# Two orders inside one batch of cross-attention: weighted sum ahead of the next keys on TensorE, head sums ahead of the keys' low part on VectorE

**Profile.** How to read it: one execution, slowest core, us unless ns; L and a number is a source line. 1 busy time by engine, 2 the same in 40 slices (tenths; PEclk the granted TensorE clock), 3 DMA queues, 4 the chain that set the end, 5 groups by cost and what they waited for, 6 DMA issues and landing times. The chain is left out here.

```text
span 1975.7 us, 45354 instructions
## 1 busy us (share of the span) xinstructions
PE 1717.8 (87%) x12656; PEld 1463.9 (74%) x12657; DVE 1063.7 (54%) x2852; ACT 864.1 (44%) x2109; POOL 877.9 (44%) x1295
## 2 busy tenths in 40 slices
PE   6899999999999999955776761999999999999970
PEld 4788888888888888842444431888888888888860
DVE  6466666666666666634777684433333333333334
ACT  2566666666666666631333232222222232222220
POOL 1455555566665555533456554421304214213316
PEclk9999999999999999977776875999999999999995
DMA  4111111111111111233322212402022022002205
GB/s 152 49 52 54 54 54 54 54 54 54 54 54 53 52 54 54 70 86 49 42 47 61 48 37 75 155 29 90 27 90 93 29 90 90 27 29 69 72 27 159
DMA packets 100834, 125.80 MB, mean 64 GB/s; under 512 B 14224, under 2 KB 86336, under 8 KB 100800
## 3 DMA queue, kind: packets, MB, share of 16 engines
q1 hardware_dynamic: 87552, 82.92, 16.0%
q0 software_dynamic: 12672, 41.95, 6.3%
q10 hardware_dynamic: 576, 0.52, 0.1%
HBM read 92.31 MB, written 33.05 MB: 63 GB/s over the span
## 5 line engine op out<-in xcount | busy, mean ns | idle before, releaser
L386 POOL TENSOR_TENSOR ctxT_lo<-ctxT_all,ctxT_hi 128x512 fp32r<-128x512 f32 x128 | 166.7, 1303 | 319.1 <-ACT ctxT_hi L531 309.3
L546 ACT ACTIVATE pr<-rows,nmax 128x257 f32<-128x257 f32 x512 | 255.2, 500 | 74.8 <-DVE nmax L604 74.8
L92 PE MATMUL p<-w_hi,xT_hi 128*128 x568 | 235.5, 415 | 1.3 <-DVE xT_lo L1494 1.3
L92 PE MATMUL p<-w_hi,xT_lo 128*128 x568 | 224.6, 395 | 0.0
L92 PE MATMUL p<-w_lo,xT_hi 128*128 x568 | 223.5, 394 | 0.0
L1510 DVE TENSOR_TENSOR h<-g,p 128x512 f32<-128x512 f32 x142 | 97.7, 688 | 214.0 <-PE p L92 214.0
L604 DVE CUSTOM_DVE_ANT_0 rows<-psc,negbias_all 128x257 f32<-128x257 f32 x512 | 197.0, 424 | 15.6 <-PE psc L466 2.2
L584 DVE TENSOR_TENSOR kT<-pk,kT 128x512 fp32r<-128x512 f32 x128 | 88.6, 692 | 194.4 <-ACT kT L536 194.4
L1300 POOL CAST w_hi<-rows 128x2048 fp32r<-128x2048 f32 x21 | 39.1, 1899 | 346.2 <-PE py L92 335.1
L1498 DVE TENSOR_TENSOR hT_lo<-phT,hT_hi 128x512 fp32r<-128x512 f32 x142 | 98.3, 692 | 144.8 <-ACT hT_hi L1433 144.8
L1433 ACT CAST hT_hi<-phT 128x512 fp32r<-128x512 f32 x142 | 83.4, 587 | 203.3 <-PE phT L1364 191.0
(11 more groups left out here) (206 smaller groups left out, 4441.2 us busy)
## 6 DMA issues: line engine op xcount, KB each, us to landing
ctxT_all<-in_ctxT SPq DMA_DIRECT2D x128, 256.0 KB, 2.8
rows<-in_w POOLq DMA_DIRECT2D x24, 1024.0 KB, 8.4
ys_scratch<-zero_rows SPq DMA_DIRECT2D x32, 288.0 KB, 3.0
xt<-xs_scratch SPq DMA_DIRECT2D x71, 128.0 KB, 2.1
ys_scratch<-ysb SPq DMA_DIRECT2D x71, 128.0 KB, 1.8
stat_spread<-stat_scratch SPq DMA_DIRECT2D x64, 128.0 KB, 5.5
out_x<-x_all SPq DMA_DIRECT2D x8, 512.0 KB, 3.5
x_all<-in_x SPq DMA_DIRECT2D x1, 3072.0 KB, 14.7
```

What stands on the lines that cost most here:

```text
L92: mm = pe.matmul(out, stationary[a], moving[b], start=(first and i == 0), stop=(last and i == len(EXACT) - 1))
L386: pool.tensor_tensor(ctxT[1][:, k % 2], raw[:, k % RING], ctxT[0][:, k % 2].bitcast(F32), ALU.subtract).then_inc(s_cl, 1)
L546: act.activation(pr[:, k % 2, g, :], sc[:, k % 2, g, :], ACT.Exp, bias=nmax[:, k % 2, g:g + 1], scale=-1.0, accum_out=rsum[:, k % 2, g:g + ...
```

**Old kernel.**

| what | value |
|---|---|
| median of three runs | 1975.24 us |
| the profiled execution's own time | 1977.49 us |
| its span in the trace | 1975.7 us |
| granted TensorE clock, mean of the span | 0.925 |
| granted clock from 190 to 900 us | 0.98 |
| TensorE busy, whole span | 1717.8 us (87%) |
| TensorE busy from 190 to 900 us | 680.48 of 710 us |
| VectorE, ScalarE, GpSimd busy from 190 to 900 us | 433.67, 460.35, 409.99 us |

**Computes.**

```python
def xattn(query_states, key_value_states, wq, wk, wv, wo, rel_bias):
    q = shape(query_states @ wq, T)          # T = 32
    k = shape(key_value_states @ wk, S)      # S = 257
    v = shape(key_value_states @ wv, S)
    scores = einsum('bhtd,bhsd->bhts', q, k) + bias
    weights = softmax(scores, axis=-1)
    attn = einsum('bhts,bhsd->bhtd', weights, v)
    return attn.reshape(B, T, D) @ wo

x = x + xattn(layernorm(x), ctx_1024, ...)
x = x + pooled_attention(layernorm(x), ...)   # cumulative sums over the tokens
x = x + mixture_of_experts(x, ...)            # 8 experts, 2 of them for each token
```

**Modification.** On TensorE the weighted sum of the batch before follows the scores directly, and the keys and values of the next batch follow each other. On VectorE `own_heads` is called before `low_k`. Nothing else differs.

```diff
@@ cross_attention, block.tensor, step @@
                     scores(j, k)
-                    if more:
-                        keys(j, k + 1)
                     if not (isinstance(j, int) and j == 0 and k == 0):
                         weigh(j - 1 if k == 0 else j, (k - 1) % RING)
                     if more:
+                        keys(j, k + 1)
                         values(j, k + 1)
                     turn(j, k)
@@ cross_attention, block.vector, step @@
                     biased(n, k, range(GROUPS))
+                    if not (isinstance(j, int) and j == 0 and k == 0):
+                        own_heads(n - 1, k - 1)
                     if more:
                         low_k(n + 1, k + 1)
-                    if not (isinstance(j, int) and j == 0 and k == 0):
-                        own_heads(n - 1, k - 1)
                     dve.wait_ge(s_exp, GROUPS * (n + 1))
```

**Effect.** Faster: a run takes 2.2% less time than it did.

The changed kernel takes 1931.12 us (median of four runs, 1930.51 to 1931.21) against 1975.11 us before: a ratio of 0.9779, 95% interval 0.9762 to 0.9796. It is 44 us faster; 1981 us had been forecast.

The account below looks back on a forecast made before the run. TensorE's order and one wait in it were taken to bound the loop: 6.15 + 0.13 = 6.28 us, 0.06 above 6.22, times 126 is +7.6 us, taken as +6: 1981 us, range 1965 to 1989 us.

Parts of the forecast that it names:

- The turning is held by the head sums: In each loop batch the turning waits on the own-heads multiply; removing this wait takes a batch from 6.22 to 6.15 us.
- The keys come later, but no new wait follows: Keys come about 1.0 us later in the loop, but scores need their low part only more than 1 us after that.
- In the loop the weighted sum waits 0.24 us on VectorE's copy, a delay of 0.13 us: In the loop the weighted sum starts 0.24 us after VectorE's copy of the turned probabilities, adding 0.13 us a batch.

**Why the prediction was wrong.**

The forecast was 1981 us, 6 us slower, out of one batch at 6.28 us instead of 6.22. The chip gave 1931.12 us, 44 us faster (ratio 0.9779, 0.9762 to 0.9796), with 5.89 us a batch instead of 6.24 in the mean of 200 to 600 us.

The cause of the gain is two changes of about the same size that TensorE's own start times show:

- A boundary less on TensorE, 0.19 us a batch. The scores use 64 rows of the array, the weighted sum 64 columns in float32, keys, values and turning all of it. Between keys and the weighted sum, and between it and the values, the next weights are not loaded ahead: the first matmul behind such a passage comes 0.20 to 0.21 us after the last one ahead of it, and where keys or values follow, their second comes 0.22 us after their first instead of 0.12. With the weighted sum between keys and values there were four such passages in a batch, with keys and values back to back three. Adding one 64-row matmul between keys and values, which makes two more passages, cost 47 us beyond a full-array matmul at the same place (1996.27 against 1949.07 us); a second 64-row one behind it only 15 us more (2011.6 us). One float32 matmul on 64 columns, the weighted sum's own kind, took the changed kernel to 2000.02 us. Whether the 64 columns are needed for that beside the type was not run; fp32r on 64 columns cost no more than a full matmul (1947.22 us).
- No wait of the turning on the head sums, 0.17 us a batch. With VectorE's order changed alone the kernel took 1955.66 us, 20.3 us less than the kernel before measured with it (1975.97); adding TensorE's order gave the other 24.5 us.

Both orders are needed: with TensorE's changed alone the head sums stood behind later keys, the turning waited 0.64 us more and the kernel took 2020.62 us.

The prediction's steps, one by one:

- "The turning is held by the head sums": right in kind, under-sized. The term was 0.07 us a batch, from 6.22 to 6.15. It measured 0.17: the gap ahead of the turning fell by 0.10 us in the mean (0.227 to 0.123; the one batch that the forecast put a number to, 0.17, was a short one), and the turning itself, up to the next scores, became 0.07 us shorter (1.033 to 0.967). Most of that is its first step, 0.160 us where it is held at its start and 0.110 where it isn't; why that step is longer is not shown. Only the gap was counted.
- "The keys come later, but no new wait follows": right. In the changed kernel the low part of the keys ends at 522.03 us in the batch looked at and the scores start at 522.93; they follow the turning at 0.203 us, as before (0.202).
- "In the loop the weighted sum waits 0.24 us on VectorE's copy, a delay of 0.13 us": this failed. From the first scores matmul to the weighted sum it is 0.922 us, and to the keys before it was 0.915, so it cost 0.01 us. The weighted sum starts 0.12 us after the copy's end, but 0.209 us after the last scores matmul, as the keys did (0.207), so it is TensorE's own passage that sets its start and no wait on the copy is seen. In the last batch, which is written out with constants and has no next keys, the weighted sum also comes 0.206 us behind the scores, so its 0.11 us was no measured price of a wait either. The 0.24 us was the distance from the head sums' multiply to the turning, carried over because the program text looks alike; the trace had an instance of the very pair in question, 0.11 us, and going by it would have given the right term. Why that other distance is longer was not settled.
- What was missing: the blocks were taken to cost the same in any order, a term put at nothing without a reason. It is the largest of the three misses: 0.19 us a batch, beside 0.12 us for the delay that did not come and 0.10 us of the turning's term. The trace before held the price. In one batch of it the first keys matmul and the first values matmul are shown 0.39 us long where their followers are 0.28, the first keys matmul comes 0.21 us after the last scores (513.58 to 513.79), and the second of each comes 0.22 us later (513.79 to 514.01, 516.45 to 516.67):

```profile
513.58 0.28 PE L466 MATMUL psc<-kT,qbd_lo 64*128 64x258 f32 x2
513.79 0.39 PE L92 MATMUL pk<-ctxT_hi,wk_hi 128*128 128x256 f32 x1
514.01 0.28 PE L92 MATMUL pk<-ctxT_lo,wk_hi 128*128 128x256 f32 x1
...
515.21 0.28 PE L92 MATMUL pk<-ctxT_hi,wk_lo 128*128 128x256 f32 x1
515.42 1.09 PE L496 MATMUL ppt<-rows 128*64 128x128 f32 x16
516.45 0.39 PE L92 MATMUL pv<-wv_hi,ctxT_hi 128*128 128x256 f32 x1
516.67 0.28 PE L92 MATMUL pv<-wv_lo,ctxT_hi 128*128 128x256 f32 x1
```

It was not counted how many passages each order has. With this term the sum is 6.24 - 0.19 - 0.17 + 0.01 = 5.89 us.

The Trainium skill, "TensorEngine Tiling (Array Packing)", Key Properties, says that changing the tiling mode drains TensorE. The trace agrees in so far as a 64-row matmul between full-array ones cost 0.37 us for the change and back, and around a float32 one on 64 columns the same steps of 0.21 us ahead and 0.22 us behind stood. For an fp32r matmul on 64 columns no cost was measured (1947.22 against 1949.07 us for the full matmul); whether the array was in another mode there no run shows. The Trainium skill, "TensorE: Matmul & The Clock Gate", Step-by-step: what each phase is for, says that weight loads are pulled ahead of running matmuls when the row groups don't conflict or when the load goes to the background weight buffer. The traces show loads one step ahead inside the blocks of keys and values and from keys to values, and none ahead at the passages to and from the scores and the weighted sum; which of the two conditions is missing there they don't show.

**What to carry to other kernels.**

When blocks of matmuls with different use of the array follow each other on a full TensorE, write down the order and count the passages between kinds; the one saved was worth 0.19 us a batch here, and putting like beside like paid though not one instruction was saved. A different shape in the code is not enough to count a passage: see from the trace whether the first weights behind it are loaded ahead. Read TensorE's boundaries from start times, not from busy shares, since the overlapping durations hide gaps of 0.1 to 0.2 us. And when work moves on one engine, move its reader with it: the same TensorE order won 24.5 us on top of VectorE's and lost 45 us without it.

**What the runs showed of the hardware.**

- A change between 64 and 128 rows of the array, or between fp32r on the full array and float32 on 64 columns, cost 0.09 us ahead of the first matmul and 0.10 us behind it, at a granted clock of 1.00, that is 2.4 GHz (all of 200 to 800 us); the weight load then starts with its matmul, where inside a block it starts a step before (519.68 for 519.68 behind the scores, 519.79 for 519.90 in the block, in the kernel with VectorE's order alone). From fp32r values to the float32 transposes of the turning, both on the full array, there was no cost: 0.123 us. A plain float32 matmul between fp32r ones on the full array was not run.
- A semaphore wait that is already met did not keep the weights from being loaded ahead: keys to values 0.120 us.
- An fp32r matmul on 64 columns of the array cost 0.11 us a batch (6.00 against 5.89), about what a full one did (0.12); in float32, on either half of the columns and with half the data columns, it cost 0.53 to 0.55 us (6.42 and 6.44).
